# Second attention: the product of a score tile one tile later, and the squares of the queries on GpSimd

### What is the reference?

```python
q = (hidden_states @ Wq + bq).reshape(b, s, NH, HD).transpose(0, 2, 1, 3)
...
q = _rmsnorm(q, qn_w)          # q * rsqrt(mean(q * q) + eps) * w
k = _rmsnorm(k, kn_w)
scores = jnp.einsum('bhsd,bhed->bhse', q, k) * scale
scores = scores + attention_mask[:, None, :, :]
probs = jax.nn.softmax(scores.astype(jnp.float32), axis=-1).astype(q.dtype)
out = jnp.einsum('bhse,bhed->bhsd', probs, v)
out = out.transpose(0, 2, 1, 3).reshape(b, s, NH * HD)
return out @ Wo
```

### What was edited?

The product of tile j+1 is now followed by the maximum of tile j+3 (before: the product of j+2). ScalarE joins tiles 2n+2 and 2n+3 in step n in place of 2n+3 and 2n+4, GpSimd splits 2n+4 and 2n+5 in place of 2n+5 and 2n+6. GpSimd squares the copied queries, and ScalarE's second pass over them is gone. TensorE's order is as it was.

```diff
+            def query_square(n):
+                if n >= NB * H1:
+                    return
+                po.wait_ge(q_T, n + 1)
+                if n >= 2:
+                    po.wait_ge(q_ss, n - 1)
+                po.tensor_tensor(qsq[:, n % 2, :], qT1[:, n % 4, :], qT1[:, n % 4, :], op=ALU.mult).then_inc(q_sq, 1)
...
             for n in range(3):
+                query_square(n)
                 query_norm(n)
             split(0)
+            query_square(3)
             split(1)
             split(2)
             split(3)
-            split(4)
             query_norm(3)
             for n in range(NB * H1):
-                split(2 * n + 5)
+                split(2 * n + 4)
                 if n % H1 == 2 and n > H1:
                     input_norm(n // H1 - 1)
-                split(2 * n + 6)
+                query_square(n + 4)
+                split(2 * n + 5)
                 if n + 4 < NB * H1:
                     query_norm(n + 4)
...
-                pe.wait_ge(q_T, n + 1)
+                pe.wait_ge(q_sq, n + 1)
                 for a in range(2):
...
-                if n >= 2:
-                    act.wait_ge(q_ss, n - 1)
+                if n >= 4:
+                    act.wait_ge(q_sq, n - 3)
...
-                nc.scalar.activation(qT1[:, n % 4, :], src, ACT.Identity, bias=bias)
-                nc.scalar.activation(qsq[:, n % 2, :], src, ACT.Square, bias=bias).then_inc(q_T, 1)
+                nc.scalar.activation(qT1[:, n % 4, :], src, ACT.Identity, bias=bias).then_inc(q_T, 1)
...
             exps1(3)
+            exps1(4)
             join(0)
-            exps1(4)
+            exps1(5)
             join(1)
-            exps1(5)
-            join(2)
             for n in range(NH):
                 query_copies(n + 4)
                 exps1(2 * n + 6)
                 o_copy(n)
+                join(2 * n + 2)
+                exps1(2 * n + 7)
                 join(2 * n + 3)
-                exps1(2 * n + 7)
-                join(2 * n + 4)
...
             softmax_max(2)
-            probabilities(1)
...
-                    probabilities(u + 2)
+                    probabilities(u + 1)
                     if u % 2 == 0 and u:
                         mean_squares(u // 2 + 2)
                     softmax_max(u + 3)
```

More of the change, by code:

```diff
@@ L235, in build_flamingo @@
         pt_done = [sem(f"pt_done{n}") for n in range(NP)]
+        q_sq = sem("q_sq")
         q_mm, q_T, q_ss, q_ms, q_r = (sem(n) for n in ("q_mm", "q_T", "q_ss", "q_ms", "q_r"))
```

### Where does the old version spend its time?

How to read it: one execution, slowest core, us unless ns; L and a number is a source line. 1 busy time by engine, 2 the same in 40 slices (tenths; PEclk the granted TensorE clock), 3 DMA queues, 4 the chain that set the end, 5 groups by cost and what they waited for, 6 DMA issues and landing times.

```text
span 1052.0 us, 15985 instructions
## 1 busy us (share of the span) xinstructions
PE 862.6 (82%) x5330; PEld 558.1 (53%) x5330; DVE 845.0 (80%) x1701; ACT 732.3 (70%) x1064; POOL 305.3 (29%) x419
## 2 busy tenths in 40 slices
PE   3877677778887888787797799999999999999665
PEld 3654223334444554454364476766776777677333
DVE  4545999999999999996663578888888887888496
ACT  0676666677867786786343488888888888888633
POOL 5540011101111110011242344444444444444122
PEclk9989666679999999999899799999999999999988
DMA  4400799999999999999402244544454444444200
GB/s 160 175 1 1 132 168 166 165 189 171 179 178 169 176 182 172 170 187 165 161 0 80 50 90 81 91 85 87 86 124 90 83 91 84 88 81 86 35 16 25
DMA packets 412849, 118.89 MB, mean 113 GB/s; under 512 B 402016, under 2 KB 409440, under 8 KB 412512
## 3 DMA queue, kind: packets, MB, share of 16 engines
q1 hardware_dynamic: 408880, 111.97, 56.9%
q10 hardware_dynamic: 3888, 5.91, 1.6%
HBM read 16.14 MB, written 1.05 MB: 16 GB/s over the span
## 4 chain that ended last, share of the span: by engine, by line
DVE 54%; issue 20%; PE 13%; ACT 8%; POOL 2%; DMA 2%; ACTq 1%; DVEq 0%; POOLq 0%; SPq 0%
DVE arena L1226 26%; DVE arena L1378 8%; DVE arena L1381 8%; PE PS L686 3%; ACT arena L1028 3%; ACT arena L875 2%; DVE arena L1387 2%; DMA arena<-in_x 1%; PE PS L585 1%; DVE arena L1365 1%; PE PS L541 1%; DVE arena L1426 1%; DMA arena<-arena 1%; POOL arena L418 1%; PE PS L446 1%
## 5 line engine op out<-in xcount | busy, mean ns | idle before, releaser
L1226 DVE TENSOR_SCALAR_CACHE_REDUCE arena<-PS,arena 128x1024 f32<-128x1024 f32 x256 | 330.2, 1311 | 20.0 <-PE PS L541 2.8
L948 ACT ACTIVATE arena<-arena 128x2048 int16<-128x2048 f32 x128 | 256.3, 2002 | 97.1 <-POOL arena L343 96.6
L541 PE MATMUL PS<-arena 128*128 128x512 bf16 x512 | 181.2, 441 | 84.1 <-DVE arena L1226 81.0
L393 POOL COPY arena<-arena 128x1024 int16<-128x1024 int16 x128 | 133.1, 1040 | 211.3 <-DVE arena L1388 211.2
L1038 ACT ACTIVATE arena<-arena 128x1024 int16<-128x1024 int16 x128 | 172.5, 1348 | 0.5 <-DMA arena<-arena 0.5
L1028 ACT ACTIVATE arena<-arena 128x512 f32<-128x512 f32 x128 | 92.4, 722 | 68.7 <-DVE arena L1381 68.7
L343 POOL TENSOR_TENSOR arena<-arena 128x1 f32<-128x1 f32 x128 | 31.2, 244 | 372.0 <-DVE arena L1226 372.0
L744 PE MATMUL PS<-arena 128*128 128x512 f32 x256 | 132.5, 600 | 1.9 <-DVE arena L1378 1.9
L755 PE MATMUL PS<-arena 128*128 128x256 f32 x512 | 122.8, 383 | 0.9 <-ACT arena L1038 0.7
L541 PEld LDWEIGHTS PS<-arena 128*128 128x128 bf16 x512 | 32.5, 101 | 167.0 <-DVE arena L1226 159.8
L755 PEld LDWEIGHTS PS<-arena 128*128 128x128 f32 x512 | 98.2, 192 | 16.2 <-ACT arena L1038 2.4
(11 more groups left out here) (175 smaller groups left out, 1286.3 us busy)
## 6 DMA issues: line engine op xcount, KB each, us to landing
arena<-arena SPq DMA_TRANSPOSE x256, 4.2
arena<-in_ctxT SPq DMA_DIRECT2D x4, 512.0 KB, 11.2
arena<-in_Wq SPq DMA_DIRECT2D x1, 2048.0 KB, 7.7
arena<-in_Wo SPq DMA_DIRECT2D x1, 2048.0 KB, 13.2
arena<-in_x ACTq DMA_DIRECT2D x1, 1024.0 KB, 10.4
arena<-in_Wg SPq DMA_DIRECT2D x1, 1024.0 KB, 5.4
arena<-in_Wu SPq DMA_DIRECT2D x1, 1024.0 KB, 7.9
arena<-in_Wd SPq DMA_DIRECT2D x1, 1024.0 KB, 5.3
```

The source lines that it names most:

```text
L393: po.tensor_copy(EP[j % NP], sE[:, j % 2, :].bitcast(i16).rearrange("p (c i) -> p i c", i=2)).then_inc(l_sp, 1)
L541: last = nc.tensor.matmul(bank(2 * half + n), QT[:, u, :], kT[:, (u % H0) // 2, half * 1024 + n * 512:half * 1024 + (n + 1) * 512], start= ...
L948: nc.scalar.activation(e16[:, u % 4, :], nS[:, u % 2, :], ACT.Exp, bias=nb1[:, u % 2:u % 2 + 1], scale=-1.0, accum_out=sA[:, u:u + 1]).the ...
L1226: V.tensor_scalar(nS[:, u % 2, half * 1024:(half + 1) * 1024], PS[:, 2 * half:2 * half + 2, :].rearrange("p a b -> p (a b)"), nsq[:, u:u + ...
```

### How long did it take before?

| | |
|---|---|
| time, median of three runs | 1059.32 us (1058.92 to 1059.4) |
| the profiled execution | 1054.07 us, span 1052.0 us |
| TensorE, share of the span | 82% |
| VectorE | 80% |
| ScalarE | 70% |
| GpSimd | 29% |
| L1365, once for each pair, first and last start | 579.5 us and 970.0 us |
| stretch 800 to 900 us: TensorE, VectorE, ScalarE, GpSimd busy | 94.76, 85.23, 85.10, 45.14 us |
| granted TensorE clock in that stretch | 1.00 |
| chain that ended last, in 780 to 815 us | VectorE L1378, L1381, L1387 and ScalarE L1028 in turn, with "issue" 32.7% |

### What was expected?

A new loop of one pair in the second attention, through the later joins, was to bind at 6.9 us a pair: 0.8 us more for some 61 pairs, 49 us, giving 1108 us, range 1083 to 1126 us.

### Did it help?

New time over old: 1.0534, so slower.

| | before | after |
|---|---|---|
| time, median of the runs | 1059.12 us (4 runs) | 1116.65 us (4 runs, 1111.18 to 1117.65) |
| ratio | | 1.0534, 95% interval 1.0499 to 1.0569 |
| the profiled execution | 1054.07 us, span 1052.0 us | 1117.65 us, span 1115.8 us |
| first copy of queries | 577.6 us | 583.3 us |
| values' matmuls of the second attention, first to last start (the last lies inside the last pair) | 601.3 to 987.1: 385.8 us | 608.1 to 1050.4: 442.3 us |

The kernel became slower by 57.5 us. The spans of the two profiles differ by 63.8 us (the profiled execution of the kernel before was 5 us shorter than its median): 5.7 us lie ahead of the first copy of queries, where the change does nothing; 1.1 us between that copy and the first values (24.8 against 23.7 us); 56.5 us between the first and the last values; 0.5 us behind them.

The account below looks back on a forecast made before the run.

Parts of the forecast that it names:

- The loop as the binding path: Second attention: values, scores, sums of squares, scaling, maximum, exponential, join close a loop of 7.0 us a pair, taken as 6.9.
- The mean squares as a part of the loop: VectorE's program, second attention: scaling of tile 2n+7 waits for the sums of squares through the mean squares ahead of it.
- The size of the sum: Second attention: 0.8 us more a pair for some 61 pairs, 49 us, giving 1108 us.
- The squares on GpSimd as free: Second attention: a product of that shape costs GpSimd 0.73 us, and GpSimd is idle for half of the stretch.
- The way to the other side: Second attention: new loop shorter through overlap, TensorE's own 5.7 us a pair bounds, kernel near 1035 us; chance of faster 0.11.
- the loop between VectorE and ScalarE: Second attention before the change: maximum, exponential, product, next scaling set the pace, 3.1 us a tile; the change opens it.

### Why was the prediction right, and where it was off?

**The main cause.** The change puts the join of an odd tile at the end of ScalarE's step, behind an exponential whose scores TensorE makes only after the values of the pair before. That closes a loop of one pair: values, scores, sums of squares, mean squares, scaling, maximum, exponential, join, values. In the changed kernel's chain one turn is 6.93 us, against 6.10 us a pair before. When only the scores were put ahead of the values in TensorE's program, all else left as changed, the time fell from 1116.65 to 1064.73 us and a pair took 6.08 us; the kernel before took 1058.7 us beside it. With the order of the change alone, squares on ScalarE as before, the kernel took 1109.86 us; with the squares alone on GpSimd and the order of before, 1065.84 us.

**The loop as the binding path: right.** The prediction read it out of the order of the programs, with 3.30 us from the values to the end of the sums of squares and 7.0 us for a turn, and took 6.9 us. Measured are 3.21 us for the first part (832.30 to 835.51) and 6.93 us for the turn. That TensorE doesn't pull the scores forward while the values wait is the point on which it rests. The Trainium skill, page "PSUM — Partial Sum Buffer", section "Engine vs sequencer instructions", says that matmuls start and complete in program order; the traces agree, since TensorE waits 1.04 us ahead of the values with the scores behind them in its program, and the exchange of the two took 52 us away.

**The mean squares as a part of the loop: right.** The prediction had VectorE's scaling wait for the sums of squares, because the mean squares stand ahead of it in VectorE's program. With the mean squares put behind the maximum in VectorE's program a pair took 6.51 us and the kernel 1089.0 us.

**The size of the sum: a little short.** It took 0.8 us more for 61 pairs, 49 us, and 1108 us as the time; the stretch of the values grew by 56.5 us, and the kernel ended at 1116.65 us. 63 steps lie between the first and the last values, and a regular one is longer by 0.82 us (6.92 less 6.10), which makes 52 us. Of the rest, 3.1 us are three pairs of 7.94 to 7.97 us, which the next paragraph explains; what is left, about 1.5 us, is mostly in the first and the last pairs, and its cause stays open.

**The squares on GpSimd as free: wrong, by some 3 to 4 us.** The prediction noted that a product of this shape takes 0.73 us on an engine that is idle for half of the stretch, and put none of it on the path. The squares themselves took 0.61 us. But GpSimd, too, came to the square behind other work of its program: three times in the steady part it had a step of the next block's input in front of a square, and waited for VectorE to feed it. The chain of the changed kernel shows one of the three (L386 is that step, L394 the square, L743 TensorE's sums of squares):

```profile
847.29 1.09 issue
...
848.42 0.08 POOL arena L386
848.50 0.59 issue
849.09 0.62 POOL arena L394
849.71 0.04 issue
849.75 0.62 PE PS L743 x4
```

In that pair the scaling starts 4.34 us after the values (846.14 to 850.48) in place of 3.31 us (832.30 to 835.61), so three such pairs cost about 3 us. With the squares back on ScalarE the stretch of the values is 437.9 us, 4.4 us shorter, and the three long pairs are gone (6.92 or 6.93 us each). The other 1.3 us can't be put down to the squares: the first pair took 8.58 us with the squares on GpSimd and 6.91 us without, but in the first 3.4 us of the former the granted TensorE clock was 0.50 of full speed (1.2 GHz), in the latter 1.00, though TensorE had been idle for 2.33 us ahead of both.

**The way to the other side: it is not there.** The prediction held it possible that the new loop would not bind and that TensorE's own work of some 5.7 us a pair would end the kernel near 1035 us. The loop did bind. The kernel with the scores ahead of the values shows, besides, what lies under it: a chain that is TensorE's own order, with ScalarE's copy of the values' result ahead of the output projection, for which TensorE is idle 0.23 us a pair. That is 6.08 us, hardly less than the 6.10 us of the loop between VectorE and ScalarE that the change was to open. So opening that loop is worth 0.02 us a regular pair there. That this kernel took 1064.73 us, against 1058.7 us for the kernel before, comes in the main from the squares: in three pairs TensorE waited for one that GpSimd made late, and they took 3.9 us more than the pairs at the same places before.

### What carries over to other kernels?

When work is moved later in one engine's program, follow the wait of whoever uses its result through the programs of all engines, and count in how many steps it comes back to itself: a chain of 7 us that comes back after two steps asks for 3.5 us a step, and the same chain closed in one step asks for all 7 (here 6.93). A stage with two limits of nearly the same length (here 6.10 and 6.08 us) gains next to nothing from the opening of one of them. An engine that is idle for half of the time isn't free for a step that others wait for: what stands ahead of it in that engine's program counts.

### What did the runs show of the hardware?

**An operation of GpSimd made operations of VectorE longer.** The clamp of 128x512 numbers (12 of them, in the steps of the next block) took 416 ns each before, and 416 ns again in the changed kernel without the squares on GpSimd. In the changed kernel its minimum, median and maximum are:

```profile
L1432 DVE TENSOR_SCALAR arena<-arena x12: 417/756/766, 644.8 to 1028.7; 128x512 f32<-128x512 f32 x12
```

The trace tells the cases apart: seven of the twelve ran into a square and took 756 to 766 ns, and the five that met no square took 417 or 418 ns. The clamp at 839.70 us ran 0.76 us beside a square that GpSimd made from 839.56 to 840.17 us: 0.34 us more, with 0.47 us of the square still to go. With VectorE's mean squares put later the clamps met the last 0.19 us of a square and took 0.06 us more. The Trainium skill, page "SBUF — State Buffer", section "Who interferes with whom", says that VectorE in its two-port modes, which a tensor_scalar can enter, and GpSimd hold a shared pair of ports for a whole instruction while the other waits. The traces agree for the squares, but not for every instruction of GpSimd: in the kernel before four of the clamps ran beside its operation on 128x2 numbers (L380, some 0.75 us long, 0.45 us of it to go) and took 416 to 418 ns. That the clamp was in a two-port mode no run here shows directly. In the changed kernel the pairs with a longer clamp were no longer than the others (6.92 or 6.93 us), so this was off the path.

**The first stretch differs from run to run.** The part ahead of the first copy of queries, which the changes leave alone, lasted 577.6 us in the profiles of the kernel before and of the kernel with the scores ahead of the values, at a mean granted TensorE clock of 0.89 and 0.88 of full speed in that stretch, and 582.1 to 583.3 us in the other four profiles, at 0.86. So 5 us between two profiles here say nothing of the change, and the stretch of the values was compared instead. What sets the clock of that stretch was not looked into.
